# The decayed state on GpSimd waits for VectorE's scan in the steady steps of a chunked delta-rule kernel

### Which function is being tuned?

```python
def step(St, inp):
    q_, k_, v_, a_, b_ = inp
    sk = jnp.einsum('bhij,bhj->bhi', St, k_)
    err = sk - v_
    Sn = a_[..., None, None] * St - b_[..., None, None] * err[..., None] * k_[..., None, :]
    o_ = jnp.einsum('bhij,bhj->bhi', Sn, q_)
    return (Sn, o_)
```

### Which lines change?

GpSimd's `state(t)` gets a further wait for 8 < t < 112: VectorE's scan count must have reached `t + 3`. Since `state(s - 2)` runs in iteration `s`, that is the end of `decays(s)`, the scan with which VectorE ends the same iteration. No instruction that computes is added, taken away or moved in its queue.

```diff
         def state(t):
 
             if not known(t) or not 0 < t % NC < NC - 1:
                 return
             pool.wait_ge(m["dma_cum"], 16 * (nz(t) + 1))
             pool.wait_ge(m["dve_z"], nk(t))
+            if EDGE < t < STEPS - 2 * EDGE:
+                pool.wait_ge(m["dve_scan"], t + 3)
             nc.gpsimd.tensor_tensor(zs[:, :, :], z[:, :, :], bc(cum[:, :, C], D),
                                     ALU.mult).then_inc(m["pool_zs"], 1)
```

### What did one profiled run look like?

The page is one execution under the profiler, slowest core; times in us unless marked ns, Lnnn a source line. Parts: engine busy times, 40 slices in busy tenths (PEclk is TensorE's granted clock), DMA queues, the critical chain, the costliest instruction groups (busy, mean ns, idle before and its releaser), DMA issues.

```text
span 2327.4 us, 66772 instructions
## 1 busy us (share of the span) xinstructions
PE 2209.8 (95%) x25520; PEld 1665.2 (72%) x25520; DVE 2011.9 (86%) x4283; ACT 2042.2 (88%) x4148; POOL 2078.2 (89%) x2159
## 2 busy tenths in 40 slices
PE   4999999999999999999999999999999999999999
PEld 2555677777777777777777777777777777777765
DVE  8888998888988888888888889888898888998644
ACT  3876899999999999999999999999999999899865
POOL 4875799999999999999999999999999999999975
PEclk8999999999999999999999999999999999999999
DMA  5342122222322222212321222212322232222001
GB/s 140 124 148 72 39 52 42 39 48 47 63 62 52 47 47 47 45 36 47 83 46 49 47 48 47 40 41 65 65 57 39 46 68 47 47 38 47 22 28 46
DMA packets 174236, 128.93 MB, mean 55 GB/s; under 512 B 122848, under 2 KB 135136, under 8 KB 173792
## 3 DMA queue, kind: packets, MB, share of 16 engines
q1 hardware_dynamic: 173920, 124.66, 24.0%
HBM read 85.69 MB, written 13.77 MB: 43 GB/s over the span
## 4 chain that ended last, share of the span: by engine, by line
POOL 41%; PE 31%; issue 13%; ACT 9%; DVE 5%; DMA 0%; SPq 0%; POOLq 0%; ACTq 0%; DVEq 0%
PE bank L3862 7%; POOL k_wide L1318 4%; POOL k_narrow L1385 4%; POOL k_wide L1377 4%; POOL k_narrow L1424 4%; PE bank L3931 3%; POOL a_q L1414 3%; POOL k_narrow L1368 3%; POOL a_k L1405 3%; POOL k_narrow L1354 3%; POOL k_solve L1431 3%; POOL a_rstd L1395 3%; POOL k_diag L1303 2%; PE bank L3829 2%; PE bank L831 2%
## 5 line engine op out<-in xcount | busy, mean ns | idle before, releaser
L1932 DVE SCALAR_TENSOR_TENSOR k_rows<-bank,k_prm,k_rows 128x511 f32<-128x511 f32 (+2 forms) x1152 | 850.1, 740 | 10.2 <-ACT k_rows L2732 4.4
L3862 PE MATMUL bank<-k_z,k_kqv 128*128 128x512 f16 x2304 | 634.0, 380 | 5.6 <-DVE k_rows L1932 4.1
L2841 ACT ACTIVATE k_wide<-bank 128x512 f16<-128x512 f32 x640 | 383.6, 600 | 83.0 <-PE bank L3697 82.4
L1864 DVE TENSOR_TENSOR k_y<-bank,k_masks 128x256 f16<-128x256 f32 x768 | 317.6, 414 | 15.0 <-PE bank L3683 14.0
L2732 ACT ACTIVATE k_rows<-bank,k_prm 128x512 f32<-128x512 f32 x384 | 299.0, 779 | 19.4 <-PE bank L3862 19.0
L3697 PE MATMUL bank<-k_wide,k_y 128*128 128x64 f16 x3072 | 271.1, 193 | 0.1
L1424 POOL TENSOR_TENSOR k_narrow<-k_narrow,k_rows 128x512 f32<-128x512 f32 x128 | 204.3, 1596 | 54.2 <-ACT k_narrow L2875 54.0
L3697 PEld LDWEIGHTS bank<-k_wide,k_y 128*128 128x128 f16 x3072 | 206.7, 98 | 43.4 <-DVE k_y L1864 1.5
L3695 PE MATMUL bank<-k_y,k_wide 128*128 128x64 f16 x2560 | 236.1, 193 | 0.9 <-DVE k_y L1864 0.7
L3683 PEld LDWEIGHTS bank<-k_wide 128*128 128x128 f16 x3072 | 169.6, 97 | 90.2 <-ACT k_wide L2841 74.0
L3862 PEld LDWEIGHTS bank<-k_z,k_kqv 128*128 128x128 f16 x2304 | 175.9, 98 | 81.1 <-issue 6.6
(11 more groups left out here) (176 smaller groups left out, 6863.8 us busy)
## 6 DMA issues: line engine op xcount, KB each, us to landing
a_decay<-decay_rows SPq DMA_DIRECT2D x128, 258.0 KB, 4.1
k_solve<-cumulative_rows SPq DMA_DIRECT2D x96, 258.0 KB, 3.7
weight_pairs<-k_wide SPq DMA_DIRECT2D x15, 512.0 KB, 3.0
k_kqv<-weight_pairs SPq DMA_DIRECT2D x9, 512.0 KB, 4.5
stream<-in_L_attn_x SPq DMA_DIRECT2D x8, 512.0 KB, 7.7
out<-stream SPq DMA_DIRECT2D x7, 512.0 KB, 2.9
k_rows<-in_L_attn_Wk SPq DMA_DIRECT2D x4, 512.0 KB, 4.6
k_rows<-in_L_attn_Wq SPq DMA_DIRECT2D x4, 512.0 KB, 5.2
```

The source lines that it names most:

```text
L1864: nc.vector.tensor_tensor(even(y16[:, j], mb), bank[LEV[par]][:, 0:U * C // 2].rearrange("p (u b m) -> p u b m", u=U, m=mb), masks[:, j].r ...
L1932: nc.vector.scalar_tensor_tensor(out=dst[:, d:S], in0=bank[PJ[j % 2]][:, 0:S - d], scalar=prm[:, i, U * (n // B) + u, TAPS - 1 - d:TAPS - ...
L2841: nc.scalar.activation(both, bank[LEV[par]][:, :].rearrange("p (two b m) -> p two b m", two=2, m=mb), ACT.Copy).then_inc(m[f"act_lev{par}" ...
L3862: mm = pe.matmul(bank[PJ[j % 2]][:, :], wt, z16[:, zh, k, cols], start=(x == 0), stop=(x == 5))
```

### How fast was the old version?

| what | value |
|---|---|
| median of 3 runs | 2329.66 us (2328.46 to 2329.69) |
| the profiled execution's own time | 2329.14 us |
| its span in the profile | 2327.4 us |
| busy: PE, VectorE (DVE), ScalarE (ACT), GpSimd (POOL) | 95%, 86%, 88%, 89% |
| chain that ended last: POOL, PE, issue, ACT, DVE | 41%, 31%, 13%, 9%, 5% |
| TensorE's granted clock, mean | 0.996 |

### Faster or slower?

The edit cost 0.83% of the run time.

| | before | after |
|---|---|---|
| median | 2329.32 us (4 runs, 2328.46 to 2329.69) | 2348.42 us (4 runs, 2348.20 to 2349.24) |
| profiled execution, its span | 2329.14 us, 2327.4 us | 2348.55 us, 2346.8 us |
| GpSimd busy | 2078.2 us | 2031.5 us |
| iteration with a state multiply, scan to scan | 16.22 us | 16.60 us |

The ratio is 1.0083, with a 95% interval of 1.0066 to 1.0101: 19.1 us slower. (The diff adds two lines, so L1385, L1424, L1834, L1891, L3775 of before are L1387, L1426, L1836, L1893, L3777 here.)

The account below looks back on a forecast made before the run. The prediction took a loop that GpSimd closes as the bound: a start 1.26 us later less 0.97 us saved gives 0.29 us, times 52 is 15 us, and 2329.7 + 15 = 2344.7 us. It predicted 2344.5 us, between 2338 and 2350.

Parts of the forecast that it names:

- The loop and its slack: GpSimd's queue from the decayed state to L1377: no gap, TensorE waits 57.2 us, VectorE's new state 81.6 us, next scan follows.
- The multiply alone takes 1.05 us, the scan gains nothing: State multiply behind the scan: 1.05 us in place of 2.02, 0.97 us shorter; VectorE's scan stays at 1.22 us.
- 52 iterations pay: Steps t = 9, 10, 13, 14 to 109, 110 meet the condition, each on the loop: 52 x 0.29 = 15 us.
- The handover, 0.08 us: From VectorE's scan end to GpSimd's multiply start: 0.08 us, read from 1226.37 to 1226.45, within the 1.26 us later start.
- The way back to the other side: Gated product in 26 steps without state multiply shifts out of the scan: 26 x 0.65 = 17 us back, about 2328 us; no separate chance.

### Why was the prediction right, and which term of it was too small?

I forecast 2344.5 us, some 15 us slower; it measured 2348.42 against 2329.32 us, 19.1 us slower.

The main cause: in 52 iterations GpSimd now stands idle until VectorE's scan has ended and for 0.17 us more, and its queue comes out 0.37 us later on a loop without slack. In one such iteration the state multiply starts 1.39 us after the scan's start in place of 0.04, which is 1.35 us later, and holds GpSimd's queue for 1.01 us in place of 1.99 (start of the multiply to start of the next instruction), which gives back 0.98. The difference is 0.37 us, and 52 x 0.37 = 19 us.

- **The loop and its slack: right.** I said that GpSimd's queue runs without a gap from the state multiply to the low half of the weights that TensorE's update needs (L1377 in the page before), that TensorE and then VectorE wait for those, and that the next scan follows. From one scan to the next, the iterations with a state multiply grew from 16.22 to 16.60 us and the other two kinds not at all. Where the same wait was put on the gated product (GpSimd's L1424) of iterations without a state multiply instead, it cost nothing where GpSimd had 0.47 us of idle time soon after (ratio 1.0001, 0.9992 to 1.0010), and 8.6 us in 26 iterations where it had none (ratio 1.0036, 1.0023 to 1.0049).
- **The multiply alone takes 1.05 us, the scan gains nothing: right.** The median fell from 2.01 to 1.05 us; the scan's median is 1.22 us in both.
- **52 iterations pay: right.** The trace shows 52 waits for the scan, 67.1 us in total.
- **The handover, 0.08 us: this is the step that missed.** This is the time from the end of VectorE's scan to the start of GpSimd's multiply, part of the 1.26 us by which I let the multiply start later in the sum 1.26 - 0.97 = 0.29 us for each iteration. I took it from a 128x4 instruction of GpSimd that waited for VectorE's small statistics. From the scan's end to the multiply's start it measured 0.17 us (1212.58 to 1212.75), and so in all 52 places. With it the sum is 0.29 + 0.09 = 0.38 us and 52 x 0.38 = 19.8 us, where I had 15; the measured 19.1 lies at that. The extra is no price of the wait instruction: with the same instruction waiting on a scan long ended, the kernel took 2328.19 us against 2328.67 for the kernel before.
- **The way back to the other side: it did not come.** The way back that I had named was that the gated product, which runs beside the scan in the iterations without a state multiply, slips out from beside it and becomes shorter. Its mean is 1.596 us in both kernels. In one such iteration it starts when ScalarE releases it, 0.35 us after the scan's start before (1217.98 to 1218.33) and 0.36 after (1227.96 to 1228.32), and takes 1.94 us in both.

What ties it together is what GpSimd has in hand during the scan. With the wait kept but the gated product ahead of the multiply, the kernel took 2328.16 us against 2328.67 before the change: the product went through the slow stretch (2.03 us) and the multiply found the scan ended (1.05 us), 3.30 us from the scan's start for both, as before the change. With GpSimd released just ahead of the scan rather than behind it, the kernel took 2329.00 us against 2328.17, though it paid a handover of 0.17 us there too: the handover ran out beside the scan.

The traces show a gain from issuing beside the scan even though GpSimd hardly moves: the multiply ended 0.84 us after the scan, while alone it needs 1.05 us. The 0.21 us that it is ahead and the 0.17 us of handover make the 0.38 us that the wait costs. The Trainium skill, "SBUF — State Buffer", section "Who interferes with whom", says that a VectorE instruction with two SBUF inputs contends with a GpSimd instruction that reads SBUF. The Trainium skill, "SBUF — State Buffer", section "Summary: rules for kernel authors", says that the one to issue second blocks fully until the first has ended. The scan has two such inputs, and VectorE's other frequent instructions here read one operand from PSUM. The traces agree with the block in that the time left after the scan is the same however early GpSimd issued (0.84 and 0.85 us at starts 0.04 and 0.26 us into the scan). They differ from a full block, which would leave the whole 1.05 us: 0.21 us of the instruction are already behind it when the scan ends.

### What carries over to other kernels?

When two engines slow each other down, compare the end of the slowed instruction with the end that it would have behind a wait: scan end + handover + its time alone. An instruction shorter by 0.96 us (2.01 to 1.05) was a loss here, as the wait brought a gap of 1.30 us. Before adding or removing such a wait, look at whether the queue behind it runs without a gap to what others wait for, and whether another instruction that is ready can take the slow stretch; take the price of the handover from the same pair of engines and an instruction of the same size, as 0.17 us measured here where a 128x4 instruction showed 0.08.

### What did the runs show of the hardware that I had not expected?

- The handover from VectorE to GpSimd was 0.17 us after the scan (1212.58 to 1212.75) and 0.17 us after a 128x256 multiply that ends ahead of the scan, both to the 128x512 state multiply, against 0.08 us from the statistics to a 128x4 instruction. Behind the scan it was 0.14 us where the gated product waited (1236.12 to 1236.26), so something other than the sizes and VectorE's instruction has a part in it. What sets the difference was not tried.
- The time that GpSimd still needs after the scan's end did not follow the time shared with it. For the state multiply it was 0.84 us after 1.18 us together and 0.85 us after 0.96 us together. I had expected a pace of a fifth beside the scan. That would have left 0.04 us more after the shorter time together; the medians over the 52 places, 0.841 and 0.843 us, differ by 0.002. The gated product, 1.27 us alone, had 1.07 us left (1219.20 to 1220.27) after 0.87 us together. A fixed part of 0.2 us that gets done ahead fits all three; what this part is was not tried.
